# A GNN residual block on one Trainium2 core: GpSimd splits half of every second adjacency block in rows 9 to 15 of the first pass

## The edit

In rows 9 to 15 GpSimd splits the second half (1024 columns) of the blocks at odd places of TensorE's order, where their place allows it, into a high f32r part and the rest; likewise the two tiles of `y1` that belong to it. TensorE then does those two products as three f32r products each (high by high, low by high, high by low). The low part lies over the block itself; the high parts and those of `y1` lie in two places that are taken out of the stream's eight. GpSimd's loop for the power -1/2 ends with row 8, and from row 9 on each power stands in its program between the splits of one row and those of the next.

The places of the stream that are left rotate in the order 2, 5, 6, 7, 0, 1, and blocks in place 7 are not split. That leaves 46 split blocks: 5, 6, 6, 8, 5, 8 and 8 in rows 9 to 15. In rows 10 to 15 the second block of the row is one of them.

```diff
@@ -39,6 +39,7 @@
 TOP = 8
 KEEP = 3
 FAR = 3
+SPLIT_ROW = 9
 BANKS1 = 6
 EARLY = 2
 HEAD_STEPS = 36
@@ -86,6 +87,10 @@
     stream = deque(range(STREAM))
     assert FAR <= LENT1
     for r in range(NB):
+        if r == SPLIT_ROW:
+            lent_slots = [slot for slot in stream if R2 <= slot < STREAM - 1][:2]
+            for slot in lent_slots:
+                stream.remove(slot)
         for k in range(NB):
             d = k - (NB - 1 - kept(r))
             if d <= 0:
@@ -185,6 +190,13 @@
 
     scanned = [m for m in range(len(pass2)) if any(first <= m <= last for first, last in scan_slots)]
     halved = [m for m in range(1, len(pass2)) if (m in scanned or m % 2) and pass2[m][1] > 1]
+
+    split1 = []
+    for r in range(SPLIT_ROW, NB):
+        row = pass1[pass1.index((r - 1, None)) + 1:pass1.index((r, None))]
+        split1 += [blk for at, blk in enumerate(row) if at % 2 and slot1(blk[0], columns(blk[0]).index(blk[1]))[0] < SLOTS1
+                   and slot1(blk[0], columns(blk[0]).index(blk[1]))[0] != STREAM - 1]
+    assert min(lent_slots) >= R2 and max(lent_slots) < STREAM - 1
 
     x_t = x.rearrange("(t p) f -> p t f", p=P)
     out_t = out.rearrange("(t p) f -> p t f", p=P)
@@ -282,6 +294,9 @@
         ycur_ready = sem("ycur_ready")
         ycur_tail = sem("ycur_tail")
         yparts = sem("yparts")
+        p1_yparts = sem("p1_yparts")
+        p1_high = sem("p1_high")
+        p1_low = sem("p1_low")
         p2_yparts = sem("p2_yparts")
         p2_high = sem("p2_high")
         p2_low = sem("p2_low")
@@ -317,10 +332,21 @@
 
         scope = ExitStack()
         s1 = maker(scope)
-        ring1 = s1("ring1", [P, SLOTS1 - 1, WB])
+        lent = ExitStack()
+        ring1 = maker(lent)("ring1", [P, STREAM - 1, WB])
+        kept1 = maker(lent)("kept1", [P, SLOTS1 - STREAM, WB])
+        lent.close()
+        ring1_low = s1("ring1_low", [P, STREAM - 1, WB], F32R)
+        kept1_low = s1("kept1_low", [P, SLOTS1 - STREAM, WB], F32R)
 
         slots1 = [ring1[:, k, :] for k in range(STREAM - 1)] + [aggT[:, LONE * BLK:]]
-        slots1 += [ring1[:, k, :] for k in range(STREAM - 1, SLOTS1 - 1)]
+        slots1 += [kept1[:, k, :] for k in range(SLOTS1 - STREAM)]
+        lows1 = [ring1_low[:, k, :] for k in range(STREAM - 1)] + [None]
+        lows1 += [kept1_low[:, k, :] for k in range(SLOTS1 - STREAM)]
+        ahigh1 = [lows1[lent_slots[0]][:, k * HW:(k + 1) * HW] for k in range(2)]
+        parts1 = [lows1[lent_slots[1]][:, k * HW:k * HW + TPB * D].rearrange("p (s t f) -> p s t f", s=2, f=D)
+                  for k in range(2)]
+
         slots1 += [aggT[:, k * WB:(k + 1) * WB] for k in range(LENT1)]
         acc = s1("acc", [P, WB])
         scope.close()
@@ -524,10 +550,46 @@
             assert n[0] == CONSTS
 
 
-            with pool.Fori(0, NB) as ib:
+            with pool.Fori(0, SPLIT_ROW) as ib:
                 pool.wait_ge(rs_ready, ib + 1)
                 pool.tensor_tensor(d1_c[:], rs_c[:], neghalf[:, 0:TPB], ALU.pow).then_inc(d1_ready, 1)
 
+            def wait_used1(r, jb):
+                completes, count = done1[r, jb]
+                pool.wait_ge(p1_rows if completes else p1_blocks, count)
+
+            def first_half_parts(c):
+
+                r, jb = split1[c]
+                k = columns(r).index(jb)
+                slot, use = slot1(r, k)
+                late = slots1[slot][:, HW:]
+                rows = y1[:, (jb * TPB + 2) * D:(jb + 1) * TPB * D].rearrange("p (t f) -> p t f", f=D)
+                y_high, y_low = parts1[c % 2][:, 0], parts1[c % 2][:, 1]
+                if c >= 2:
+                    wait_used1(*split1[c - 2])
+                else:
+                    for lent_slot in lent_slots:
+                        was_r, was_k = holder[lent_slot]
+                        wait_used1(was_r, columns(was_r)[was_k])
+                        pool.wait_ge(rows_added, (NB - 1) * was_r + max(was_k, 1))
+                pool.wait_ge(y1_ready, jb + 1)
+                pool.tensor_copy(y_high, rows).then_inc(p1_yparts, 1)
+                pool.wait_ge(p1_yparts, 2 * c + 1)
+                pool.tensor_tensor(y_low, rows, y_high.bitcast(F32), ALU.subtract).then_inc(p1_yparts, 1)
+                pool.wait_ge(loaded[slot], 16 * (use + 1))
+                pool.tensor_copy(ahigh1[c % 2], late).then_inc(p1_high, 1)
+                pool.wait_ge(p1_high, c + 1)
+                pool.wait_ge(rows_added, (NB - 1) * r + max(k, 1))
+                pool.tensor_tensor(lows1[slot][:, HW:], late, ahigh1[c % 2].bitcast(F32),
+                                   ALU.subtract).then_inc(p1_low, 1)
+
+            for r, jb in pass1[pass1.index((SPLIT_ROW - 1, None)) + 1:]:
+                if jb is None:
+                    pool.wait_ge(rs_ready, r + 1)
+                    pool.tensor_tensor(d1_c[:], rs_c[:], neghalf[:, 0:TPB], ALU.pow).then_inc(d1_ready, 1)
+                elif (r, jb) in split1:
+                    first_half_parts(split1.index((r, jb)))
 
             def half_parts(c):
 
@@ -811,10 +873,23 @@
                     pe.wait_ge(agg_saved, r - BANKS1 + 1)
                 if jb >= r:
                     pe.wait_ge(y1_ready, jb + 1)
+                bank = banks1[r % BANKS1]
                 for jt in range(TPB):
-                    mm = pe.matmul(banks1[r % BANKS1], y1[:, (jb * TPB + jt) * D:(jb * TPB + jt + 1) * D],
-                                   slots1[slot][:, jt * BLK:(jt + 1) * BLK],
-                                   start=(r not in begun and jt == 0), stop=(jb == last_of[r] and jt == TPB - 1))
+                    cols = slice(jt * BLK, (jt + 1) * BLK)
+                    last = jb == last_of[r] and jt == TPB - 1
+                    if (r, jb) in split1 and jt >= 2:
+                        c = split1.index((r, jb))
+                        if jt == 2:
+                            pe.wait_ge(p1_yparts, 2 * (c + 1))
+                            pe.wait_ge(p1_low, c + 1)
+                        yh, yl = parts1[c % 2][:, 0, jt - 2, :], parts1[c % 2][:, 1, jt - 2, :]
+                        ah = ahigh1[c % 2][:, (jt - 2) * BLK:(jt - 1) * BLK]
+                        pe.matmul(bank, yh, ah, start=False, stop=False)
+                        pe.matmul(bank, yl, ah, start=False, stop=False)
+                        mm = pe.matmul(bank, yh, lows1[slot][:, cols], start=False, stop=last)
+                    else:
+                        mm = pe.matmul(bank, y1[:, (jb * TPB + jt) * D:(jb * TPB + jt + 1) * D], slots1[slot][:, cols],
+                                       start=(r not in begun and jt == 0), stop=last)
                 begun.add(r)
                 mm.then_inc(p1_rows if done1[r, jb][0] else p1_blocks, 1)
 
```

## The program it belongs to

```
# x: 8192x128 f32, adj: 8192x8192 f32 (about 0.2% non-zero), k = 4
d   = 1/sqrt(adj.sum(-1))
z   = leaky_relu(d[:,None] * (adj @ (d[:,None]*x)) @ W1 + b1, 0.1)
d2  = max(|z_i|^2 + |z_j|^2 - 2 z z^T, 0)
S   = exp(-sqrt(d2 + 1e-10)/2), kept for each row's 4 nearest only, 0 elsewhere
A2  = S + adj
e   = 1/sqrt(A2.sum(-1))
out = layernorm(x + e[:,None]*(A2 @ (e[:,None]*x)) @ W2 + b2)
```

## Where the time went without the edit

| what | before |
|---|---|
| time, median of 3 (lowest to highest) | 2779.88 us (2779.71 to 2781.07) |
| profiled execution: its own time, its span | 2783.19 us, 2781.4 us |
| TensorE busy over the span | 2541.6 us (91%) |
| VectorE / ScalarE / GpSimd busy | 2111.4 / 1137.8 / 1071.8 us |
| rows 9 to 15 of the first pass, in the timeline | 421 to 821 us |
| in 472 to 520: TensorE busy, VectorE busy, granted clock, DMA share | 46.52 of 48, 33.85, 1.00, 0.81 |
| in 571 to 626: the same | 55.00 of 55, 36.30, 1.00, 0.74 |

### One profiled run, no edit

How to read it: one execution, slowest core, us unless ns; L and a number is a source line. 1 busy time by engine, 2 the same in 40 slices (tenths; PEclk the granted TensorE clock), 3 DMA queues, 4 the chain that set the end, 5 groups by cost and what they waited for, 6 DMA issues and landing times.

```text
span 2781.4 us, 23811 instructions
## 1 busy us (share of the span) xinstructions
PE 2541.6 (91%) x8172; PEld 1515.0 (54%) x8172; DVE 2111.4 (76%) x2265; ACT 1137.8 (41%) x1259; POOL 1071.8 (39%) x863
## 2 busy tenths in 40 slices
PE   0458899999999999996999999999999999999988
PEld 0123344444445767654677776776777676444444
DVE  5888867756633887668999999999999999233356
ACT  0000000000001656447878887787878877000000
POOL 0000000000002677800654455554554554677760
PEclk9779999999999999999999999999999999999999
DMA  9999878867646455550344443444444445999983
GB/s 368 398 394 401 371 315 346 337 268 326 267 181 212 152 184 189 206 192 24 121 157 164 156 166 138 165 159 145 163 154 167 151 154 195 387 391 389 386 313 129
DMA packets 116551, 659.28 MB, mean 237 GB/s; under 512 B 14160, under 2 KB 31056, under 8 KB 41296
## 3 DMA queue, kind: packets, MB, share of 16 engines
q1 hardware_dynamic: 95344, 624.14, 58.9%
q0 software_dynamic: 10496, 25.18, 2.7%
q10 hardware_dynamic: 10592, 8.46, 0.9%
HBM read 649.33 MB, written 8.39 MB: 236 GB/s over the span
## 4 chain that ended last, share of the span: by engine, by line
PE 46%; issue 35%; POOL 8%; DVE 7%; ACT 3%; DMA 0%; DVEq 0%; POOLq 0%; ACTq 0%
PE pp L943 9%; POOL rows L656 8%; PE gb L857 7%; PE gb L859 7%; PE gb L858 7%; PE pp L885 5%; DVE cand L1142 3%; DVE cand_at L1154 2%; PE pp L938 2%; PE pp L939 2%; PE pp L937 2%; ACT y L716 1%; PE pp L882 1%; PE pp L881 1%; PE pp L883 1%
## 5 line engine op out<-in xcount | busy, mean ns | idle before, releaser
L1022 DVE TENSOR_TENSOR acc<-acc,ring 128x2048 f32<-128x2048 f32 x199 | 456.1, 2292 | 152.4 <-DMA ring<-adjb 149.9
L716 ACT ACTIVATE y<-gb 128x1024 f32<-128x1024 f32 x448 | 458.3, 1023 | 260.1 <-PE gb L859 223.8
L1142 DVE MAX8 cand<-y 128x8 f32<-128x2048 f32 x224 | 511.0, 2281 | 59.0 <-ACT y L716 58.6
L708 ACT ACTIVATE gb<-sqb 128x1024 f32<-128x1024 f32 x512 | 526.9, 1029 | 16.5 <-PE gb L899 0.3
L857 PE MATMUL gb<-zTh 128*128 128x512 f32 x1024 | 489.9, 478 | 33.6 <-ACT gb L708 33.6
L1154 DVE FIND_INDEX8 cand_at<-cand,y 128x8 uint32<-128x2048 f32 x224 | 511.6, 2284 | 0.3 <-issue 0.3
L943 PE MATMUL pp<-ring,ycur 128*128 128x512 f32 x912 | 430.6, 593 | 0.3 <-issue 0.3
L859 PE MATMUL gb<-zTh,zTl 128*128 128x512 f32 x1024 | 405.8, 396 | 0.0
L858 PE MATMUL gb<-zTl,zTh 128*128 128x512 f32 x1024 | 404.3, 395 | 0.0
L815 PE MATMUL gb<-ring,y 128*128 128x512 f32 x696 | 322.4, 619 | 41.0 <-ACT d_all L676 22.1
L617 POOL TENSOR_TENSOR ring_low<-ring,ahigh 128x1024 fp32r<-128x1024 f32 x144 | 344.6, 2393 | 11.6
(11 more groups left out here) (132 smaller groups left out, 2515.0 us busy)
## 6 DMA issues: line engine op xcount, KB each, us to landing
ring<-adjb SPq DMA_DIRECT2D x489, 1024.0 KB, 5.8
a_tail<-adjb SPq DMA_DIRECT2D x70, 1024.0 KB, 12.2
aggT<-adjb SPq DMA_DIRECT2D x28, 1024.0 KB, 13.0
xw_g<-xT POOLq DMA_DIRECT2D x8, 512.0 KB, 4.2
ycur<-x SPq DMA_DIRECT2D x8, 512.0 KB, 6.2
yw_table<-xw_g POOLq DMA_DIRECT2D x8, 512.0 KB, 4.3
rows<-yw_table,nb_all POOLq DMA_INDIRECT x256, 5.7
out<-y_out ACTq DMA_DIRECT2D x7, 512.0 KB, 6.8
```

Of the source, the lines that this page charges most:

```text
L708: act.activation(gb[:, 2 * h:2 * h + 2, :].rearrange("p a b -> p (a b)"), sqb[:, cols], ACT.Copy).then_inc(seeded, 1)
L716: act.activation(keys_of(e)[:, h * HW:(h + 1) * HW], gb[:, 2 * h:2 * h + 2, :].rearrange("p a b -> p (a b)"), ACT.Copy).then_inc(half_read ...
L1022: dve.tensor_tensor(acc[:], slots1[before] if k == 1 else acc[:], slots1[slot], ALU.add).then_inc(rows_added, 1)
L1142: dve.max(best, keys_of(e)).then_inc(knn_step, 1)
```

## On the chip

The kernel now needs 4.3% more time.

| what | before | after |
|---|---|---|
| time, median (lowest to highest) | 2780.48 us (2779.71 to 2782.64) | 2900.74 us (2896.6 to 2902.67) |
| ratio, 95% interval | | 1.0432 (1.042 to 1.0445) |
| profiled execution: its own time, its span | 2783.19, 2781.4 us | 2901.23, 2899.4 us |
| rows 9 to 15 of the first pass, from one reduction of row sums to the last | 399.1 us (421.36 to 820.50) | 516.6 us (421.23 to 937.80) |

The account below looks back on a forecast made before the run. TensorE was taken to bound rows 9 to 15. From 2779.9 us, minus 15.6 for cheaper products, plus 18 for waits at row starts, plus 7 for lower clock, came 2789 us, range 2776 to 2799; slower by over 0.2% had chance 0.60.

Parts of the forecast that it names:

- TensorE bounds rows 9 to 15: In 571 to 626 us TensorE is busy all the time, VectorE and DMA have a quarter or more to spare.
- The gain: In rows 9 to 15 a split block takes TensorE 3.10 us, not 3.45; 46 save 15.6 us.
- A split was priced at 4.66 us: GpSimd's time for one split, read from 906.60 to 908.88 + 2.38 in the kernel before.
- later splits of a row come in time: After a row's first split no waits: GpSimd needs 4.66 us for two blocks that take TensorE 6.5.
- A wait was forecast where a row starts: Rows 10 to 15: parts there at 585.5, TensorE wants them at 582.55; 3.0 us six times, 18 us.
- The lower clock after a wait: After each of six waits TensorE's products run slower, 14 us if all do; half taken, 7 us.
- The two places taken from the loads' eight: Six places in the stream may delay a load or two, 0 to 3 us, as the DMA has slack.

## Afterwards

### Why the prediction was wrong

A split is GpSimd's work on one block: four operations that make the two f32r parts which TensorE's cheaper products need. The forecast was 2789 us (2776 to 2799), slower; measured were 2900.7 us against 2780.5 before. The direction was right, the size was off by 112 us. **The main cause of the loss is that GpSimd's operations and VectorE's two-input adds hold each other up in rows 9 to 15:** with VectorE's 2.29 us adds there replaced by MAX8 of the same blocks, one input and 2.295 us long (this leaves those row sums out), the changed kernel took 2773.1 us, 0.30% faster than the kernel before in place of 4.32% slower. TensorE's waits for GpSimd's parts fell from 92.8 to 5.9 us. The same replacement in the kernel before changed nothing (0.9998, 0.9988 to 1.0007).

- TensorE bounds rows 9 to 15, so its time there counts in full. This was right: of the 117.5 us more, 94.4 are idle time and 23.2 busy time of TensorE.
- The gain was put at 0.34 us for a split block, 15.6 us for 46. This was about right: with 34 splits, none before the sixth block of a row, and MAX8 in place of the adds the kernel was 0.56% faster (0.39 to 0.72%), which is 11 to 20 us, and 34 splits should give 11.6.
- A split was priced at 4.66 us of GpSimd's time. **This is the step that failed.** The price came from rows of the second pass, and there VectorE was at work too, but on one-input operations. This is its timeline in the kernel before, beside the cast and the subtraction that gave the price (906.60 to 911.26):

```profile
905.26 2.29 DVE L1142 MAX8 cand<-y 128x8 f32<-128x2048 f32 x1 [1.70 <-ACT y L716]
...
907.78 2.28 DVE L1154 FIND_INDEX8 cand_at<-cand,y 128x8 uint32<-128x2048 f32 x1
```

  In the first pass VectorE adds two inputs from SBUF, and a split beside such adds took 12.6 us. A sign of it stood in the trace of the kernel before. GpSimd's power -1/2, always the same 128x4 elements, took 2.96 us at the end of seven rows from 422 to 756 us, where an add was under way when it began, and 1.01 us at the end of the last, where VectorE was idle:

```profile
577.63 2.29 DVE L1022 TENSOR_TENSOR acc<-ring 128x2048 f32<-128x2048 f32 x1 [1.98 <-PE gb L804]
...
821.73 1.01 POOL L529 TENSOR_TENSOR d_c<-rs_c,neghalf 128x4 f32<-128x4 f32 x1 [63.16 <-ACT rs_c L670]
```

  The step after it, that later splits of a row come in time since 4.66 us are less than TensorE's 6.5 us for two blocks, failed as well: waits in the middle of the rows made about 52 of the 92.8 us. The Trainium skill, SBUF — State Buffer, section Who interferes with whom, says that a VectorE instruction with two SBUF inputs contends with a GpSimd instruction that reads SBUF, and that one with a single input outside the two-port modes doesn't. The traces agree: a cast of 1024 columns took 3.10 us beside adds and 1.04 beside MAX8.
- A wait was forecast where a row starts, since GpSimd can't begin the row's first split before the power of the row before; it was put at 3.0 us in six rows, 18 us. The mechanism was right, and its size was off: the waits were 2.16, 5.98, 8.04, 8.04, 8.04 and 8.05 us, 40.3 in sum. With MAX8 in place of the adds they were 5.9 us in all. So the 3.0 us already held contention, as GpSimd's power takes 1.01 us beside MAX8 and was read as 2.96.
- The lower clock after a wait was put at 7 us. It was the second term by size, at an estimated 39 us: TensorE was busy for 23.2 us longer in rows 9 to 15, though the cheaper products should have taken 15.6 us off, and the granted clock there was 0.90 in place of 0.99. After one wait of 8.04 us the products took 0.63 us, not 0.39, with a granted clock of 0.50 (the lower level, 1.2 GHz) in 629 to 631 us; in 633 to 640 it was 1.00 again. As the waits fell to 5.9 us with MAX8, this loss hangs on the same step.
- The two places taken from the loads' eight were put at 0 to 3 us. With six places and no split at all the kernel took 2780.4 us, a ratio of 1.0002 (0.9992 to 1.0012).

The early splits of a row and the contention make each other worse; their costs do not simply add:

| ratio to the kernel before | adds (two inputs) | MAX8 (one input) |
|---|---|---|
| all 46 splits | 1.0432 | 0.9970 |
| 34 splits, from the sixth block of a row on | 1.0236 | 0.9944 |

The splits in the first five blocks of a row cost 2.0% (54 us) with contention and 0.3% (7 us) without, where the two intervals just touch. In this both the place behind the power and the contention of 12 more splits are contained, which no run parts; the waits at the row starts were 40.3 of the 92.8 us. Contention does not need the waits for parts to cost: with the split operations made but unused by TensorE, the kernel still took 1.66% longer (1.49 to 1.83%), through late row sums (22.3 us of waits) and late scaled rows of x. That was not foreseen either.

Two things stay open. MAX8 differs from the add in its inputs and also writes 8 columns, not 2048; no run here tells a conflict of reads from one of writes. And which shares of the 120 us fall to GpSimd's longer operations and to VectorE's was not tried.

### What to carry to other kernels

A duration is a price only for the neighbours that it was read beside: before work is given to an idle GpSimd, look at what VectorE does in that stretch, and take the price from rows where it does the same. Engines that are 5% busy (GpSimd) and 64% (VectorE) can still have too little room together: here GpSimd's split took 12.6 us in place of 4.66, and three adds 10.09 us in place of 6.94. If such a split is wanted, these runs speak for placing it where VectorE runs one-input operations or pauses, and not close behind a step that the same engine has to do first.

### What the runs showed of the hardware

- Beside two-input adds of 2048 columns (2.29 us) the four operations of the split at 447.62 us grew by 1.9 to 2.1 us each, whatever their size: 0.40 to 2.46, 0.73 to 2.65, 1.04 to 3.10, 2.35 to 4.26 us. It looks as if each waits for the add that is under way. By this, four small operations would lose more than one large one; that was not tried.
- Even a GpSimd operation on 128x4 elements is caught: the power took 2.96 us at the end of seven rows of the kernel before and 1.01 us with MAX8 in place of the adds. In the row at 577 us it ended 0.87 us after the add that had been under way, and the next add, begun at 579.96, took its usual 2.29 us: so small an operation did not hold VectorE up.
- Larger ones did. An estimate from the rows: three adds alone (6.94 us), the large cast (1.04) and the large subtraction (2.35) make 10.3 us one after the other, and the three adds beside those two took 10.09.
- MAX8 took 2.295 us beside the splits and the same 2.295 us in the kernel before with the same replacement, where GpSimd has no splits; GpSimd's large subtraction beside it took 2.36 us.
